# Cross attention on one core: f32 matmul groups of eight key tiles joined in one batch, PSUM banks shared out anew

**Profile.** The page is one execution under the profiler, slowest core; times in us unless marked ns, Lnnn a source line. Parts: engine busy times, 40 slices in busy tenths (PEclk is TensorE's granted clock), DMA queues, the critical chain, the costliest instruction groups (busy, mean ns, idle before and its releaser), DMA issues. The chain is left out here.

```text
span 3501.4 us, 39504 instructions
## 1 busy us (share of the span) xinstructions
PE 3326.5 (95%) x15864; PEld 1793.9 (51%) x15864; DVE 1724.3 (49%) x1693; ACT 1652.6 (47%) x2727; POOL 1365.3 (39%) x573
## 2 busy tenths in 40 slices
PE   7999999969999999999999999999999996879899
PEld 5888888854443443443433443443443432734677
DVE  4222222217556556556556556556556532555343
ACT  3333333313555555555565565565565563257100
POOL 0000000022555555555555555555555564226100
PEclk9999999987999999999999999999999998979899
DMA  5555555563232232242242242242242202452011
GB/s 186 194 194 194 194 193 194 195 166 76 63 89 51 66 89 51 62 93 51 60 95 51 59 96 51 58 97 51 54 101 51 54 13 91 162 164 54 26 49 48
DMA packets 148067, 340.34 MB, mean 97 GB/s; under 512 B 12040, under 2 KB 78216, under 8 KB 134032
## 3 DMA queue, kind: packets, MB, share of 16 engines
q1 hardware_dynamic: 147888, 337.87, 34.5%
HBM read 216.19 MB, written 121.63 MB: 96 GB/s over the span
## 5 line engine op out<-in xcount | busy, mean ns | idle before, releaser
L467 DVE TENSOR_REDUCE tile_max<-ps_max 128x1 f32<-128x1024 f32 x1024 | 1228.6, 1222 | 824.4 <-PE ps_max L517 824.4
L425 ACT ACTIVATE prob<-ps_score 128x512 f32<-128x512 f32 x2048 | 1187.1, 598 | 843.4 <-PE ps_score L534 808.2
L505 POOL TENSOR_TENSOR pair<-prob 128x1024 f32<-128x1024 f32 x512 | 1217.7, 2378 | 926.8 <-ACT prob L425 926.8
L517 PE MATMUL ps_max<-kst,qst 96*128 96x512 f32 x2048 | 929.4, 458 | 37.4 <-ACT idr L412 27.4
L534 PE MATMUL ps_score<-qst,kst 97*128 97x512 f32 x2048 | 870.4, 426 | 27.3 <-ACT prob L425 9.5
L517 PEld LDWEIGHTS ps_max<-kst,qst 96*128 96x128 f32 x2048 | 391.3, 193 | 779.5 <-issue 612.1
L545 PE MATMUL ps_out<-prob,val 128*32 128x512 f32 x4096 | 545.5, 605 | 0.0
L534 PEld LDWEIGHTS ps_score<-qst,kst 97*128 97x128 f32 x2048 | 384.7, 188 | 293.4 <-ACT prob L425 260.1
L499 POOL MEMSET kst<- 1x24576 f32 x1 | 20.6, 20572 | 761.0 <-POOLq L236 761.0
L555 PE MATMUL ps_den<-pair,ones 128*32 128x512 f32 x2048 | 272.7, 605 | 1.3 <-POOL pair L505 1.3
L301 DVE TENSOR_TENSOR clo<-raw,chi 128x2048 fp32r<-128x2048 f32 x31 | 71.1, 2292 | 365.0 <-ACT chi L283 365.0
(11 more groups left out here) (205 smaller groups left out, 2371.1 us busy)
## 6 DMA issues: line engine op xcount, KB each, us to landing
kst<-k_split SPq DMA_DIRECT2D x96, 1024.0 KB, 11.8
raw<-in_ctx_t SPq DMA_DIRECT2D x32, 1024.0 KB, 6.0
k_split<-p_kh SPq DMA_DIRECT2D x128, 256.0 KB, 3.1
k_split<-p_kl SPq DMA_DIRECT2D x128, 256.0 KB, 3.4
v_cross<-p_val SPq DMA_DIRECT2D x32, 1024.0 KB, 5.1
val<-v_cross SPq DMA_DIRECT2D x32, 1024.0 KB, 17.7
e_raw<-in_expert_w SPq DMA_DIRECT2D x8, 1024.0 KB, 4.9
qst<-q_split SPq DMA_DIRECT2D x96, 64.0 KB, 12.2
```

What stands on the lines that cost most here:

```text
L425: act.activation(prob[:, tile % RING, :], ps_s[:, S % 2, :], ACT.Exp, scale=SCALE).then_inc(score_used, 1)
L467: dve.tensor_reduce(tile_max[:, n % 2, k // WIDE, k % WIDE:k % WIDE + 1], ps_m[:, 2 * (U % 2):2 * (U % 2) + 2, :].rearrange("p a k -> p (a ...
L505: pool.tensor_tensor(pair[:, k % 4], prob[:, s:s + 2, :], prob[:, s + 2:s + 4, :], ALU.add).then_inc(summed, 1)
L517: mm = pe.matmul(ps_m[:, 2 * (U % 2) + x % 2, :], qst[0:STACK, n % 3, t * P:(t + 1) * P], kst[0:STACK, n % 3, c * KC:(c + 1) * KC], start= ...
```

**Old kernel.**

| | before |
|---|---|
| time, median of 3 runs | 3506.5 us (3504.2 to 3507.73) |
| the profiled execution's own time, span | 3503.2 us, 3501.4 us |
| PE busy | 3326.5 us (95%) |
| DVE, ACT, POOL busy | 1724.3, 1652.6, 1365.3 us (49, 47, 39%) |
| maxima, L467 DVE, 128x1024, x1024 | 1228.6 us busy, 1222 ns each |
| exponentials, L425 ACT, 128x512, x2048 | 1187.1 us busy, 598 ns each |
| pair sums, L505 POOL, 128x1024, x512 | 1217.7 us busy, 2378 ns each |
| from 855 to 2920 us: weight loads of scores (L534) wait for exponentials | 256.3 us |
| the same stretch: weight loads of maxima (L517) wait for reductions | 56.4 us |
| the same stretch: granted clock of TensorE | 1.00 |

**Computes.**

```python
q, k, v = query @ Wq.T + bq, key @ Wk.T + bk, value @ Wv.T + bv      # key = value = ctx, 2 x 8192 x 512
scores = jnp.einsum('bqhd,bkhd->bhqk', q, k) / np.sqrt(HEAD_DIM)
probs = jax.nn.softmax(scores, axis=-1)
out = jnp.einsum('bhqk,bkhd->bqhd', probs, v)
```

**Patch.** The maxima get two single banks (2048 reductions 512 wide), the scores two pairs of banks (1024 exponentials 1024 wide, one count of the semaphore for each). The two value groups of a set of eight tiles and the denominators of the set before it are issued in a row, after the fourth score tile of the next set. The fold issues denominators first, one bank each. The shift of the next head stands at tile 58.

```diff
-    TURN = 57
+    TURN = 29
-        ps_m, ps_s, ps_o, ps_d = bank("ps_max", 4), bank("ps_score", 2), bank("ps_out", 1), bank("ps_den", 1)
+        ps_m, ps_s, ps_o, ps_d = bank("ps_max", 2), bank("ps_score", 4), bank("ps_out", 1), bank("ps_den", 1)
...
-                act.activation(prob[:, tile % RING, :], ps_s[:, S % 2, :], ACT.Exp, scale=SCALE).then_inc(score_used, 1)
+                act.activation(prob[:, tile % RING:tile % RING + 2, :], ps_s[:, 2 * (S % 2):2 * (S % 2) + 2, :], ACT.Exp, scale=SCALE).then_inc(score_used, 1)
...
-                dve.tensor_reduce(tile_max[:, n % 2, k // WIDE, k % WIDE:k % WIDE + 1],
-                                  ps_m[:, 2 * (U % 2):2 * (U % 2) + 2, :].rearrange("p a k -> p (a k)"), AX_X, ALU.max,
+                dve.tensor_reduce(tile_max[:, n % 2, i // CHUNKS, i % CHUNKS:i % CHUNKS + 1], ps_m[:, U % 2, :], AX_X, ALU.max,
                                   negate=True).then_inc(max_used, 1)
...
-                if x % 2 == 0 and U >= 2:
+                if U >= 2:
                     pe.wait_ge(max_used, U - 1)
...
-                mm = pe.matmul(ps_m[:, 2 * (U % 2) + x % 2, :], qst[0:STACK, n % 3, t * P:(t + 1) * P],
-                               kst[0:STACK, n % 3, c * KC:(c + 1) * KC], start=True, stop=True)
-                if x % 2 == 1:
-                    mm.then_inc(max_mm, 1)
+                pe.matmul(ps_m[:, U % 2, :], qst[0:STACK, n % 3, t * P:(t + 1) * P],
+                          kst[0:STACK, n % 3, c * KC:(c + 1) * KC], start=True, stop=True).then_inc(max_mm, 1)
...
-                pe.wait_ge(score_used, max(S - 1, use_of_shift(n) + 1))
-                pe.matmul(ps_s[:, S % 2, :], kst[0:STACK + 1, n % 3, i * P:(i + 1) * P], qst[0:STACK + 1, n % 3, :],
-                          start=True, stop=True).then_inc(score_mm, 1)
+                if i % 2 == 0:
+                    pe.wait_ge(score_used, max(S - 1, use_of_shift(n) + 1))
+                mm = pe.matmul(ps_s[:, 2 * (S % 2) + i % 2, :], kst[0:STACK + 1, n % 3, i * P:(i + 1) * P], qst[0:STACK + 1, n % 3, :],
+                               start=True, stop=True)
+                if i % 2 == 1:
+                    mm.then_inc(score_mm, 1)
...
-                    if x % TILES == 3 and n + 1 < HEADS:
+                    if i == 2 * TURN and n + 1 < HEADS:
                         shift(n + 1)
                     scores(n, i)
-                    if i % HG == 2 and TILES * n + i >= 6:
-                        values((TILES * n + i - 6) // HG)
-                    if i % 8 == 7 and TILES * n + i >= 15:
-                        denominators((TILES * n + i - 15) // 8)
+
+                    k = (TILES * n + i) // 8
+                    if i % 8 == 3 and k:
+                        values(2 * k - 2)
+                        values(2 * k - 1)
+                        if k >= 2:
+                            denominators(k - 2)
```

More of the change, by code:

```diff
@@ L330, in attend_context @@
     TILES = KEYS // P
-    PAIRS = TILES // 2
-    WIDE = KEYS // (2 * KC)
+    CHUNKS = KEYS // KC
+    SETS = TILES // 8
     LEAD = 10
-    TURN = 57
+    TURN = 29
     RING = 16
@@ L348, in attend_context @@
         inv, att = sb("inv", [P, T]), sb("att", [P, 2, T])
-        tile_max = sb("tile_max", [P, 2, TT, WIDE])
+        tile_max = sb("tile_max", [P, 2, TT, CHUNKS])
         nmax_w = sb("nmax_w", [P, TT, P], F32R)
@@ L356, in attend_context @@
         pv_mm, summed, den_mm = sem("pv_mm"), sem("summed"), sem("den_mm")
-        out_kept, den_kept, inv_made, biased, stored = (sem("out_kept"), sem("den_kept"), sem("inv_made"),
-                                                        sem("biased"), sem("stored"))
+        out_kept, den_kept, biased, stored = sem("out_kept"), sem("den_kept"), sem("biased"), sem("stored")
         block = ctx.enter_context(nc.Block())
[L363 to L369, removed]
+        PAIRS = TILES // 2
+        use_of_score = lambda n, i: 1 + (PAIRS + 1) * n + i // 2 + (1 if i // 2 >= TURN and n + 1 < HEADS else 0)
+        use_of_shift = lambda n: 0 if n == 0 else 1 + (PAIRS + 1) * (n - 1) + TURN
+        first_after = lambda m: min(TILES * (HG * m + HG + 1) + 22 + LEAD, TILES * HEADS)
+        use_of_max = lambda x: x + 2 * sum(first_after(m) <= x for m in range(B * G))
+        use_of_fold = lambda m: first_after(m) + 2 * m
         @block.sync
@@ L416, in shift @@
                 act.wait_ge(score_mm, S + 1)
-                act.activation(qst[STACK:STACK + 1, n % 3, :], ps_s[STACK:STACK + 1, S % 2, :], ACT.Copy).then_inc(score_used, 1)
+                act.activation(qst[STACK:STACK + 1, n % 3, :], ps_s[STACK:STACK + 1, 2 * (S % 2), :], ACT.Copy).then_inc(score_used, 1)
             def exp(n, i):
@@ L429, in keep_out @@
                 if n >= HG and n % HG == 0:
-                    act.wait_ge(max_used, use_of_fold(n // HG - 1) + 1)
+                    act.wait_ge(max_used, use_of_fold(n // HG - 1) + 2)
                 act.copy(out_s[:, n % HG, :], ps_o[:, 0, :]).then_inc(out_kept, 1)
             def keep_den(n):
-                act.wait_ge(den_mm, TILES // 8 * (n + 1))
+                act.wait_ge(den_mm, SETS * (n + 1))
                 act.copy(den_s[:, n % HG, :], ps_d[:, 0, :]).then_inc(den_kept, 1)
             def bias(m):
-                act.wait_ge(max_used, use_of_fold(m) + 1)
+                act.wait_ge(max_used, use_of_fold(m) + 2)
                 if m >= 2:
@@ L444, in _ @@
             for n in range(HEADS):
-                for i in range(TILES):
-                    if i == TURN and n + 1 < HEADS:
+                for i in range(0, TILES, 2):
+                    if i == 2 * TURN and n + 1 < HEADS:
                         shift(n + 1)
@@ L450, in _ @@
                         keep_out(n - 1)
-                    if n and i == 8:
+                    if n and i == 10:
                         keep_den(n - 1)
@@ L462, in _, with maxima @@
             dve.memset(fp(nmax_w[:]), 0.0).then_inc(ready, 1)
-            def maxima(y):
-                U, n, k = use_of_max(y), y // PAIRS, y % PAIRS
+            def maxima(x):
+                U, n, i = use_of_max(x), x // TILES, x % TILES
                 dve.wait_ge(max_mm, U + 1)
-                dve.tensor_reduce(tile_max[:, n % 2, k // WIDE, k % WIDE:k % WIDE + 1],
-                                  ps_m[:, 2 * (U % 2):2 * (U % 2) + 2, :].rearrange("p a k -> p (a k)"), AX_X, ALU.max,
+                dve.tensor_reduce(tile_max[:, n % 2, i // CHUNKS, i % CHUNKS:i % CHUNKS + 1], ps_m[:, U % 2, :], AX_X, ALU.max,
                                   negate=True).then_inc(max_used, 1)
             def shift(n):
-                dve.wait_ge(max_used, use_of_max(PAIRS * (n + 1) - 1) + 1)
+                dve.wait_ge(max_used, use_of_max(TILES * (n + 1) - 1) + 1)
                 if n:
@@ L481, in divide @@
                 dve.wait_ge(max_mm, U + 1)
-                dve.reciprocal(inv[:], ps_m[:, 2 * (U % 2) + 1, :]).then_inc(inv_made, 1)
-                dve.wait_ge(inv_made, m + 1)
+                dve.reciprocal(inv[:], ps_m[:, U % 2, :]).then_inc(max_used, 1)
+                dve.wait_ge(max_used, U + 1)
+                dve.wait_ge(max_mm, U + 2)
                 if m >= 2:
                     dve.wait_ge(stored, 16 * (m - 1))
-                dve.tensor_tensor(att[:, m % 2, :], ps_m[:, 2 * (U % 2), :], inv[:], ALU.mult).then_inc(max_used, 1)
+                dve.tensor_tensor(att[:, m % 2, :], ps_m[:, (U + 1) % 2, :], inv[:], ALU.mult).then_inc(max_used, 1)
             for n in range(HEADS):
-                for k in range(PAIRS):
-                    y = PAIRS * n + k
-                    if n > HG and n % HG == 1 and y == first_after(n // HG - 1):
+                for i in range(TILES):
+                    x = TILES * n + i
+                    if n > HG and n % HG == 1 and x == first_after(n // HG - 1):
                         divide(n // HG - 1)
-                    maxima(y)
+                    maxima(x)
                 shift(n)
@@ L509, in max_scores @@
             def max_scores(x):
-                n, i, y = x // TILES, x % TILES, x // 2
-                t, c, U = i // (2 * WIDE), i % (2 * WIDE), use_of_max(y)
-                if x % 2 == 0 and U >= 2:
+                n, i, U = x // TILES, x % TILES, use_of_max(x)
+                t, c = i // CHUNKS, i % CHUNKS
+                if U >= 2:
                     pe.wait_ge(max_used, U - 1)
@@ L527, in shift @@
                 for t in range(TT):
-                    mm = pe.matmul(ps_s[:, S % 2, t * P:(t + 1) * P], nmax_w[:, t, :], idr[:], start=True, stop=True)
+                    mm = pe.matmul(ps_s[:, 2 * (S % 2), t * P:(t + 1) * P], nmax_w[:, t, :], idr[:], start=True, stop=True)
                 mm.then_inc(score_mm, 1)
@@ L549, in denominators @@
             def denominators(d):
-                n, k = 8 * d // TILES, d % (TILES // 8)
+                n, k = 8 * d // TILES, d % SETS
                 if k == 0 and n:
@@ L555, in denominators @@
```

(25 more changed lines are left out.)

**Outcome.** The kernel needs nearly the same time, 0.22% less.

The changed kernel took 3501.7 us (median of 20 runs, 3486.8 to 3507.3), the kernel before 3507.4 us (20 runs, 3500.8 to 3515.6): a ratio of 0.9978, 95% interval 0.9968 to 0.9988. It is faster by 5.6 us, where 36 us were forecast; the time lies inside the range that was given, and the gain is a sixth of the forecast. The profiled execution (3507.25 us, the slowest of the 20) has a span of 3505.5 us.

The account below looks back on a forecast made before the run. No engine was taken as full: a loop through buffers, with TensorE's order, set each set's length, and VectorE's reductions would bound it after. Terms of -27, -15 and +7 us summed to -35 us: 3470 us, range 3380 to 3555 us.

Parts of the forecast that it names:

- most of what TensorE gains turns into a wait for VectorE: Set of eight key tiles: VectorE's reductions through two banks hold it at 7.95 us, against 8.06 before.
- the 27 us forecast: Sets with maxima: 7.95 us in place of 8.06 us each, -27 us over 248 sets.
- the longer opening and the divisions +7 us: Outside the ordinary sets: the longer opening and the divisions together add 7 us to the kernel.
- easier scores around the shifts and in the last head give perhaps -15 us: Scores around the shifts and in the last head: they get easier, perhaps -15 us.
- The strongest way to the other side: Set: f32 groups keep 1.00 us, reductions cost 0.69; set 8.4 us, kernel about 3590; slower by over 0.2% had chance 0.28.

**Why the gain was a sixth of the forecast.**

**The main cause.** The change has a part that gains and a part that gives nearly all of it back. With the three f32 groups of a set (eight key tiles) joined in a batch and the banks left as they were, the kernel took 3428.3 us, 78 us less than before (ratio 0.9782); the whole change took 3501.7 us (ratio 0.9978). So in the joined order the new sharing of the banks costs about 70 us (0.0196 of 3506 us). The set itself makes most of it: it takes 7.59 us with the old banks and 7.84 us with the new ones, 62 us over the 248 sets with maxima; the place of the shift and the order inside the fold, which the run with the joining alone left as before, are in the 70 us too. The sharing does what it was meant to: in the joined order TensorE's wait for exponentials is 366.7 us with the old banks and 30.9 us with the new. But the maxima had to give up two banks, and the wait for their reductions is 524.1 us in place of 46.9. After a batch both kernels go through a chain of narrow steps on two buffers, exponentials at about 0.6 us each with the old banks and reductions at 0.64 us each with the new ones. That the reductions bound the changed set is shown: with each of them over half of its columns the set took 7.02 us and the kernel 3294.2 us. That the difference of the two steps makes the 0.25 us is read from the traces and not tested.

**The set: right in mechanism, better than forecast.** The forecast said that most of what TensorE gains turns into a wait for VectorE, and so it was. It built the set as 4.6 us to the eighth maxima matmul, 0.66 us to the batch and 2.7 us of batch, 7.95 us. Measured were 4.46, 0.66 and 2.72 us, 7.84 us in all. Only the cost of a reduction in a row was off, 0.64 us instead of 0.66. Over 248 sets the gain was about 54 us (8.06 less 7.84 each), twice the 27 us forecast.

**The step that failed: "the longer opening and the divisions +7 us".** It measured about 45 us. Of that 36 us are the divisions. Every four heads a fold through the maxima's banks lets VectorE divide, beginning with a reciprocal of 3.36 us. Seven heads contain a fold, and such a head took 2.8 us more than its neighbours before (67.9 against 65.1) and 8.0 us more after (71.7 against 63.7), 5.2 us each. The forecast gives its 7 us without a working; it does not ask what TensorE has to do while VectorE divides. Before, a value group and a denominator group of 1.06 us each stood right behind the fold; joined, they had been issued two tiles earlier, and TensorE waited 3.53 us for the bank instead of 1.81. And then the granted clock fell to 0.50, and the following batch took 4.50 us in place of 2.72. With the fold moved ahead of the batch, so that the same reciprocal runs behind f32 work, the clock stayed at 1.00, these heads took 66.3 us, and the kernel took 3464.8 us, close to the 3470 us of the forecast. With the reciprocal replaced by an operation of 0.69 us, which leaves the division out, it took 3461.7 us, and these heads 66.5 us, 36 us less in all seven; shorter waits gave 18.7 us of that (24.7 to 6.0 us), the low clock the remaining 18. The low clock's share also shows by itself: with half reductions and the long reciprocal, the one head with a wait of 3.53 us and no fall of the clock took 62.6 us, the six with a fall 63.9 to 65.7 us.

The Trainium skill's page "TensorE: Matmul & The Clock Gate", section "HAM oscillation — how this bites in real kernels", tells of a kernel whose waits for a transfer bring TensorE's clock down to half, so that the next tile starts slow, in every round. The trace agrees in part: a stretch at 0.50 follows each of the seven folds, and none is left where the wait was covered, but TensorE took up matmuls at 1121.71 us at 1.00, and the clock fell only between 1123 and 1124 us (0.70 there). Nor was it every round with half reductions: one of seven waits of 3.5 us passed without a fall.

**The opening.** The other 9.3 us: in the first head only maxima are made, at a clock of 0.50, and with 64 narrow reductions through two single banks they were ready at 833.7 us, with 32 wide ones through two pairs at 824.4 us. The other runs agree: 826.0 us with the old banks and the joined order, 834.3 and 835.2 us with the new banks and the reciprocal made short or the fold moved, and 825.7 us with the new banks and half reductions.

**A second term that failed: "easier scores around the shifts and in the last head give perhaps -15 us".** It came out near +6 us. The last head gave 6.6 us: from the last maxima to the last division the kernel took 67.2 us in place of 73.8 (2860.8 to 2928.0 against 2856.7 to 2930.5). But the set with the shift, which puts the next head's maximum in its row, did not get easier: it took 8.89 us (955.20 to 964.09) against 8.68 us (945.52 to 954.20), and its surplus over the other sets grew from 0.62 to 1.05 us, 13 us over 31 heads. The shift now takes one of two pairs of score banks, and the next score waits 0.50 us for the exponential that holds the other; that this makes the surplus was not tested.

**The sum again, from the trace.** Ordinary gain of a head, 1.4 us times 31: -43. Folds +36, opening +9, the first head 2 us dearer than that gain, last head -7: -3 us, and the traces show -2.5 us at the last division (2928.0 against 2930.5). The 6.6 us that the profiled execution is longer behind that point lie in stages the change does not touch (577.5 against 570.9 us); the other four traces have 569.0 to 573.9 us there, and the medians, 5.6 us apart, are the result. The profiled execution is the slowest of 20, at a mean clock of 0.960; the two fastest took 3486.8 us at 0.967. So the low clock need not have cost as much in every execution as in this one, and the split above is that of this trace.

The strongest way to the other side, groups of 1.00 us each and reductions of 0.69 us, did not happen: the three groups took 2.72 us and a reduction 0.64 us. What separated the forecast from the result was not in the set, which gained 27 us more than forecast, but in the seven folds, the opening, the shifts and the last head, which together came out 59 us dearer. That the kernel still came out on the forecast's side is in part luck: the two errors have opposite signs, and 5.6 of the 36 us were left.

**What to carry to other kernels.**

Before work of one kind is joined into a batch, look at what else leaned on it where it stood: here the f32 groups had been hiding a reciprocal, and the gap they left cost 36 us at seven folds, half of it longer waits and half of it the lower clock behind them. When buffers move from one loop to another, price both loops by their step times: in the joined order the new banks took away 336 us of waits for exponentials (366.7 to 30.9) and brought 477 us of waits for reductions (46.9 to 524.1). And a change made of two parts is worth two runs, each part by itself; here the joining was run alone, and what the new banks do without it stays open.

**What the runs showed of the hardware.**

The clock did not fall during the wait for the reciprocal but after it: TensorE took up matmuls again at 1121.71 us, and the granted clock, 1.00 (2.4 GHz) until then, was 0.70 from 1123 to 1124 us and 0.50 (1.2 GHz) from 1124 to 1128 us, through dense work. Such a fall cost about 2.5 us: from the end of the wait to the end of the next batch were 9.37 us, and 6.87 us with the reciprocal made short. Waits of about 1 us at the same place (the fold moved, or the reciprocal short) and the wait of 1.81 us in the kernel before left the clock at 1.00. A wait of 3.5 us did not always bring it down: with half reductions it fell behind six of seven.

f32 groups that follow each other start every 0.87 us (two in 1.74 us, and 0.98 us from the last to the next matmul of another kind), where each stood alone with 1.00 us. A reciprocal of 128x512 takes 3357 ns where a multiply and add of the same tile takes 691 ns. A reduction of 128x512 out of PSUM takes 686 ns in the mean, and one of 128x256 424 ns; in a row they come every 0.64 and every 0.49 us (eight in 5.14 us, five in 2.46 us).
